# Scores of two or four heads in one bank for the narrow pieces of a causal attention, and the maxima turned after the tenth step's products

**Trace summary.** One profiled execution on the slowest core, in us unless ns is written; L12 is line 12 of the kernel. 1 busy time (PEld: TensorE's weight loads), 2 busy tenths in 40 slices (PEclk: granted clock), 3 DMA queues, 4 the chain that ended last, 5 costly groups with the idle time before them and its releaser, 6 DMA issues. The chain is left out here.

```text
span 1756.9 us, 27876 instructions
## 1 busy us (share of the span) xinstructions
PE 1505.8 (86%) x10048; PEld 1083.1 (62%) x10048; DVE 1101.2 (63%) x2542; ACT 770.8 (44%) x1681; POOL 717.6 (41%) x629
## 2 busy tenths in 40 slices
PE   3528999999974799999989998999963999999996
PEld 2427999999963235435534554444432899999995
DVE  6653455555535878878978799778634654455552
ACT  1122434344422165665656656666642344434341
POOL 2673555555535303500440336030143455555562
PEclk7559999999986699999989999999985999999998
DMA  9337333444224311221121312231112444333441
GB/s 346 118 104 226 94 92 93 97 97 97 25 25 146 118 36 30 84 74 38 40 72 56 117 31 71 75 111 49 33 48 96 121 97 97 94 92 93 97 97 64
DMA packets 129735, 157.79 MB, mean 90 GB/s; under 512 B 15419, under 2 KB 118405, under 8 KB 129488
## 3 DMA queue, kind: packets, MB, share of 16 engines
q1 hardware_dynamic: 104016, 121.70, 21.9%
q0 software_dynamic: 24192, 33.69, 10.0%
q10 hardware_dynamic: 1392, 0.63, 0.1%
HBM read 92.45 MB, written 68.85 MB: 92 GB/s over the span
## 5 line engine op out<-in xcount | busy, mean ns | idle before, releaser
L1011 ACT ACTIVATE PR<-bank 128x512 f32<-128x512 f32 (+3 forms) x768 | 349.9, 491 | 213.5 <-PE bank L1001 155.5
L951 DVE TENSOR_REDUCE MX<-bank 128x1 f32<-128x512 f32 (+3 forms) x608 | 366.0, 656 | 78.3 <-PE bank L940 46.7
L582 DVE CAST HH<-GE 128x512 fp32r<-128x512 f32 x256 | 116.2, 454 | 329.1 <-ACT GE L539 326.6
L668 POOL DMA_INDIRECT token_sum<-YS,GOAL x120 | 198.2, 1652 | 301.2 <-ACT YS L557 251.4
L539 ACT ACTIVATE GE<-bank 128x512 f32<-128x512 f32 x256 | 153.7, 601 | 341.8 <-PE bank L486 329.3
L499 PE MATMUL bank<-W2H,HH 128*128 128x256 f32 x1024 | 291.1, 284 | 8.8 <-DVE HL L584 8.8
L499 PE MATMUL bank<-W2L,HH 128*128 128x256 f32 x1024 | 291.0, 284 | 0.0
L499 PE MATMUL bank<-W2H,HL 128*128 128x256 f32 x1024 | 290.1, 283 | 0.0
L998 PE MATMUL bank<-STQ,STK 99*128 99x512 bf16 (+3 forms) x768 | 248.6, 335 | 17.6 <-ACT PR L1011 13.5
L936 PE MATMUL bank<-STK,STQ 96*128 96x512 bf16 (+3 forms) x768 | 236.8, 345 | 19.9 <-DVE MX L951 15.1
L499 PEld LDWEIGHTS bank<-W2H,HH 128*128 128x128 f32 x1024 | 194.4, 190 | 19.0 <-DVE HL L584 10.7
(11 more groups left out here) (144 smaller groups left out, 2288.7 us busy)
## 6 DMA issues: line engine op xcount, KB each, us to landing
WRAW<-in_L_ffn_w_dram SPq DMA_DIRECT2D x32, 1024.0 KB, 9.0
XR<-expert_rows SPq DMA_DIRECT2D x32, 518.0 KB, 5.1
qk_parts<-PT SPq DMA_DIRECT2D x32, 384.0 KB, 2.6
STQ<-qk_parts SPq DMA_DIRECT2D x192, 64.0 KB, 2.3
STK<-qk_parts SPq DMA_DIRECT2D x192, 64.0 KB, 2.3
expert_rows<-ZERO SPq DMA_DIRECT2D x16, 518.0 KB, 11.3
token_sum<-X SPq DMA_DIRECT2D x8, 1024.0 KB, 6.4
X<-in_L_attn_x_dram SPq DMA_DIRECT2D x4, 1024.0 KB, 15.7
```

The lines of the kernel that those rows point to most:

```text
L582: nc.vector.tensor_copy(HH[:, f % 4, :], GE[:, f % 2, :]).then_inc(s["h_hi"], 1)
L668: nc.gpsimd.indirect_dma_start(out=acc[ph][:, :], out_offset=bass.IndirectOffsetOnAxis(ap=GOAL[:, k, t:t + 1], axis=0), in_=YS[k][:, t, :] ...
L951: nc.vector.tensor_reduce(rows, o, AX.X, ALU.max).then_inc(at["mx_red"], 1)
L1011: nc.scalar.activation(PR[:, n % (2 * GH), 0:cols], STB[n % 2][:, 0:cols], ACT.Exp, scale=SCORE_SCALE).then_inc(at["exp"], 1)
```

**Starting point.**

| what | value |
|---|---|
| median of three runs (lowest to highest) | 1765.4 us (1762.85 to 1766.34) |
| the profiled execution | 1758.81 us, span 1756.9 us |
| TensorE products, VectorE, ScalarE busy in the whole span | 86%, 63%, 44% |
| exponentials of L1011, 480 to 1290 us: 128x512, 384, 256, 128 | 596, 492, 384, 278 ns each |
| score products and mask products of L998 and L1001 in the page | 768 of L998; in the trace 504 records of L1001 |

**Computes.**

```python
scores = jnp.einsum('bhqd,bhkd->bhqk', q, k) / jnp.sqrt(jnp.float32(HEAD_DIM))
causal = jnp.where(jnp.tril(jnp.ones((S, S), jnp.float32)) == 0, -1000000000.0, 0.0)
attn = jax.nn.softmax(scores + causal, axis=-1)
out = jnp.einsum('bhqk,bhkd->bhqd', attn, v)
...
x = x + 0.5 * _L0_ffn_ref(_layernorm(x, axis=-1), ...)
x = x + _L0_attn_ref(_layernorm(x, axis=-1), ...)
x = x + 0.5 * _L0_ffn_ref(_layernorm(x, axis=-1), ...)
```

**Patch.** For pieces of 256 and 128 columns, the scores of two or four heads go side by side into one bank, with one mask product and one exponential over all of them; the counts of `st` and `exp` go by these units. TensorE turns the maxima behind the last score of step 9 rather than behind its first, and VectorE splits them at the end of its step 9, behind the step's jobs, rather than at its start.

```diff
+TOGETHER = [max(1, C // cols) for _, _, _, cols in PIECES]
+EXP_UNITS = [[tuple(range(h, h + n)) for h in range(0, GH, n)] for n in TOGETHER]
+EXP_BEFORE = [sum(len(u) for u in EXP_UNITS[:p]) for p in range(NP_ + 1)]
+EXP_N = EXP_BEFORE[NP_]
+def exp_count(step):
+    return step // NP_ * EXP_N + EXP_BEFORE[step % NP_]
...
-        def score_pe(pe, b, step, h):
+        def score_pe(pe, b, step, k):
...
-            n = step * GH + h
-            pe.wait_ge(at["exp"], STEPS * GH * b + n + 1)
+            n = exp_count(step) + k
+            pe.wait_ge(at["exp"], EXP_BATCH * b + n + 1)
...
-            ins = nc.tensor.matmul(STB[n % 2][:, 0:cols], STK[g % 2][0:ROWS, h, j * P:j * P + P],
-                                   STQ[g % 2][0:ROWS, h, q0:q0 + cols], start=True, stop=not DIAG[p])
+            o = STB[n % 2][:, 0:len(heads) * cols].rearrange("p (h n) -> p h n", n=cols)
+            for i, h in enumerate(heads):
+                ins = nc.tensor.matmul(o[:, i, :], STK[g % 2][0:ROWS, h, j * P:j * P + P],
+                                       STQ[g % 2][0:ROWS, h, q0:q0 + cols], start=(i == 0),
+                                       stop=not DIAG[p] and i == len(heads) - 1, skip_group_check=True)
             if DIAG[p]:
-                ins = nc.tensor.matmul(STB[n % 2][:, 0:P], MASK16[:, :], ID16[:, :], start=False, stop=True)
+                ident16 = ID16[:, :].unsqueeze(1).to_broadcast([P, len(heads), P])
+                ins = nc.tensor.matmul(o[:, :, 0:P], MASK16[:, :], ident16, start=False, stop=True, skip_group_check=True)
...
-            for h in range(GH):
-                n = step * GH + h
...
-                nc.scalar.activation(PR[:, n % (2 * GH), 0:cols], STB[n % 2][:, 0:cols], ACT.Exp,
+            for k, heads in enumerate(EXP_UNITS[p]):
+                n = exp_count(step) + k
...
+                nc.scalar.activation(PR[:, first:first + len(heads), 0:cols],
+                                     STB[n % 2][:, 0:len(heads) * cols].rearrange("p (h n) -> p h n", n=cols), ACT.Exp,
...
         def groups_pe(pe, b, prev, pre):
...
-                for h in range(GH):
-                    score_pe(pe, b, step, h)
-                    if h == 0:
-                        for u in max_ends(b, step, pre, MAX_LAST + 1):
-                            max_turn_pe(pe, *u)
-                    if h == 1:
+                for k, heads in enumerate(EXP_UNITS[step % NP_]):
+                    score_pe(pe, b, step, k)
+                    if 1 in heads:
...
-                    for piece in of_head(pieces, h):
-                        max_pe(pe, *piece)
+                    for h in heads:
+                        for piece in of_head(pieces, h):
+                            max_pe(pe, *piece)
+                for u in max_ends(b, step, pre, MAX_LAST + 1):
+                    max_turn_pe(pe, *u)
...
         def groups_dve(dve, b, prev, pre):
             for step in range(STEPS):
-                for u in max_ends(b, step, pre, MAX_LAST + 1):
-                    max_split_dve(dve, *u)
...
                 for u in max_ends(b, step, pre, MAX_LAST):
                     max_join_dve(dve, *u)
+                for u in max_ends(b, step, pre, MAX_LAST + 1):
+                    max_split_dve(dve, *u)
```

More of the change, by code:

```diff
@@ L68 @@
 STEPS = NG * NP_
+EXP_BATCH = NG * EXP_N
 VW = HD + 1
@@ L878, in next_stack_sync @@
                 return
-            sp.wait_ge(at["st"], (STEPS * b + NP_ * g + (8 if half == 0 else NP_)) * GH)
+            sp.wait_ge(at["st"], EXP_BATCH * b + exp_count(NP_ * g + (8 if half == 0 else NP_)))
             stack_sync(sp, *after(b, g, 2), half)
@@ L988, in max_split_dve @@
             nc.vector.tensor_copy(M3[:, 2, :], MR[:, :]).then_inc(at["m3"], 1)
-        def score_pe(pe, b, step, h):
+        def score_pe(pe, b, step, k):
             g, p = divmod(step, NP_)
             c, j, off, cols = PIECES[p]
-            if p == 0 and h == 0:
+            heads = EXP_UNITS[p][k]
+            if p == 0 and k == 0:
                 pe.wait_ge(at["m_row"], 16 * (4 * b + g + 1))
-            n = step * GH + h
-            pe.wait_ge(at["exp"], STEPS * GH * b + n + 1)
+            n = exp_count(step) + k
+            pe.wait_ge(at["exp"], EXP_BATCH * b + n + 1)
             q0 = c * C + off
-            ins = nc.tensor.matmul(STB[n % 2][:, 0:cols], STK[g % 2][0:ROWS, h, j * P:j * P + P],
-                                   STQ[g % 2][0:ROWS, h, q0:q0 + cols], start=True, stop=not DIAG[p])
+            o = STB[n % 2][:, 0:len(heads) * cols].rearrange("p (h n) -> p h n", n=cols)
[3 more added lines that the diff above has]
+                                       stop=not DIAG[p] and i == len(heads) - 1, skip_group_check=True)
             if DIAG[p]:
-                ins = nc.tensor.matmul(STB[n % 2][:, 0:P], MASK16[:, :], ID16[:, :], start=False, stop=True)
+                ident16 = ID16[:, :].unsqueeze(1).to_broadcast([P, len(heads), P])
+                ins = nc.tensor.matmul(o[:, :, 0:P], MASK16[:, :], ident16, start=False, stop=True, skip_group_check=True)
             ins.then_inc(at["st"], 1)
@@ L1007, in exp_act @@
             act.wait_ge(at["pv"], STEPS * b + step + 1)
-            for h in range(GH):
-                n = step * GH + h
-                act.wait_ge(at["st"], STEPS * GH * b + n + 1)
-                nc.scalar.activation(PR[:, n % (2 * GH), 0:cols], STB[n % 2][:, 0:cols], ACT.Exp,
+            for k, heads in enumerate(EXP_UNITS[p]):
+                n = exp_count(step) + k
+                act.wait_ge(at["st"], EXP_BATCH * b + n + 1)
+                first = step % 2 * GH + heads[0]
+                nc.scalar.activation(PR[:, first:first + len(heads), 0:cols],
+                                     STB[n % 2][:, 0:len(heads) * cols].rearrange("p (h n) -> p h n", n=cols), ACT.Exp,
                                      scale=SCORE_SCALE).then_inc(at["exp"], 1)
-                if h == 2:
+                if 2 in heads:
                     for u in outputs(b, step, 1, prev):
@@ L1019, in value_pe @@
             c, j, off, cols = PIECES[p]
-            pe.wait_ge(at["exp"], 2 + STEPS * GH * b + (step + 1) * GH)
+            pe.wait_ge(at["exp"], 2 + EXP_BATCH * b + exp_count(step + 1))
             if step == 0:
```

**Effect.** Change in run time: -0.2%.

| what | before | after |
|---|---|---|
| median of 20 runs each, us (lowest to highest) | 1765.24 (1757.58 to 1767.61) | 1760.28 (1756.84 to 1765.19) |
| ratio after to before, with its 95% interval | | 0.998 (0.9971 to 0.999) |
| the profiled execution, us | 1758.81 | 1757.50 |
| TensorE, VectorE, ScalarE busy from 610 to 1240 us | 582.8, 512.9, 380.6 | 582.7, 514.1, 365.0 |

The kernel is 5.0 us faster by the medians; by the ratio, which goes by all runs, it is 3.5 us (1.8 to 5.1). The two profiled executions lie only 1.3 us apart, since that of before was among its faster ones; so the profiles are used to place waits, and the medians and ratios to say what they are worth.

A forecast was written before the change was run, and what follows sets the result against it. TensorE was taken as the bound, 93% busy from 610 to 1240 us. With 18 us won and 10 lost, 1765 - 8, of which 6 were kept, gave 1759.5 us, range 1746 to 1771 us.

The forecast's parts named there:

- Where the bound lies: From 610 to 1240 us TensorE is busy 93%; only its standing still, about 47 us, can be won.
- The turn's wait: TensorE's 12.5 us wait for the joined maxima: 11 us won, 2 us more as VectorE's other work precedes the split.
- The merging: Narrow pieces: 4 us won of TensorE's 12.8 us of waits for exponentials, 1 us for dropped instructions.
- What is given back at the slot passages: Two passages where VectorE's slot computation now precedes the split: some 3 us lost at each.
- the row's second transfer: Transfer of the maxima row before the next group's first product: about 1.9 us if no longer than the first, leaving 1.6 spare.
- The passages without side work: Four passages: the transpose moves some 1.3 us behind the tenth step's products, eating the spare time and about 1 us more.
- The way to the other side: Maxima row becomes the limit in most of 15 passages, each losing about 1.5 us more than it gains: 1772 us; slower 0.26.
- The sum: Whole kernel: 18 us won, 10 lost, so 1765 - 8, of which 6 kept: 1759.5 us.

**Why the prediction came out right in time and only partly in its reasons.**

The predicted time was 1759.5 us and the measured one is 1760.3. The main cause of the gain is that TensorE no longer waits for the joined maxima before it can turn them: this wait fell from 12.5 us in 13 cases to 1.5 us in one, and with the turn's move alone the kernel took 1755.4 us against 1763.3 us, a ratio of 0.9954 (0.9934 to 0.9974); on a second chip it was 0.9957 (0.9939 to 0.9976). What stands against it is a new wait: in the whole change TensorE stands for the row of maxima in front of the next group's first product at six of the fifteen passages from one group of heads to the next, 9.7 us in sum, where it stood at none. The total came out near by luck in part: the turn's move won more than was counted and the merging less.

- **Where the bound lies.** Said: TensorE at 93% in the attention, so only its standing still can be won. This held: ScalarE lost 15.6 us of work between 610 and 1240 us, and the merging alone, which spares ScalarE as much, gave a ratio of 0.999 (0.9973 to 1.0006).
- **The turn's wait.** Said: 11 us of the 12.5 are won, and 2 us more because other work of VectorE precedes the split. The first is in the profile, 11.0 us less. The second has no wait of its own to show it, and VectorE's wait for the turn grew from 8.2 to 16.3 us; but the three passages with a projection of the batch before (from group 0 to 1 of batches 1, 2 and 3), where TensorE had not waited for the maxima, became 0.6 us shorter each, which comes near it.
- **The merging, the step that failed.** The prediction counted "4 us of them, and 1 us for the dropped instructions". With the merging alone the wait for exponentials fell by 1.3 us (12.8 to 11.5), the wait for reductions grew by 2.3 us (15.1 to 17.4), and the median lay 1.3 us below the kernel before, not resolved from nothing. The waits for exponentials were mostly at the wide pieces, which the merging doesn't touch: in the profile before, the pieces of 512 and 384 columns had 10.4 of the 12.8 us, and the pieces of 256 and 128 columns the 2.5 us at the end of these lines, less than the 4 that were counted (busy us and mean ns; then the idle time before them, us, and what ended it).

```profile
L998 PE MATMUL bank<-STQ,STK 99*128 99x256 bf16 x124 | 32.4, 287 | 3.2 <-ACT PR L1011 2.0
...
L998 PE MATMUL bank<-STQ,STK 99*128 99x128 bf16 x124 | 26.7, 223 | 0.5 <-ACT PR L1011 0.5
```

Beside the moved turn the merging also came with a wait that had not been counted: TensorE stood for the row for 9.7 and 10.3 us in two profiles of the whole change, and for 5.7 and 5.9 us in two with the turn's move alone.
- **What is given back at the slot passages.** Said: some 3 us at each of two passages, because the slot computation precedes the split and the row of maxima comes late. In the change itself this held. VectorE went from the slots to the split without a wait (it waited for the turn in 14 of 16 cases, and these are the other two), and TensorE stood for 2.34 and 2.36 us in front of the next group's first product. From the first exponential of the tenth step to the first of the next group's second step, the passages became 3.1 and 3.2 us longer in the first profile (11.4 to 14.6). Some 2.0 us of that is the first product's coming later (10.2 in place of 8.3 us behind that start); the rest came with the clock at half behind it, which was not in the sum. One size was off: the row's second transfer was put at about 1.9 us, and where TensorE stood for it in that profile, the product ran 2.1 to 2.5 us behind its issue. And lifting this one cause is no cure. With the split put ahead of the slot computation the row came in good time, but VectorE now stood 1.48 us for the late turn, and TensorE waited 2.27 us for the reductions that VectorE did behind turn, split and slots.
- **What was not foreseen.** In the passages from group 1 to 2 of batches 1 and 2, where VectorE has statistics of a neighbouring batch behind the split, beside a projection, 1.7 and 2.0 us were lost. VectorE stands 1.1 us for the turn there, and splits and statistics come behind it. With the turn moved alone it was 0.6 us each and no fall of the clock; with both parts the clock fell in these two passages in both profiles of the change, but not in that of the kernel with the split put ahead of the slot computation, so the fall is no fixed consequence. Turn and split put back at these two, a third one with statistics and the two slot passages brought these five of the fifteen passages between groups back to the lengths of the merging alone, and the time to 1755.0 us against 1761.0 us for the whole change on the same chip.
- **The passages without side work.** Said: at four passages the spare time and about 1 us more is eaten. With the 0.8 us won at each turn this comes to about no change. In batch 0, the passages from group 0 to 1 and from group 3 to the next batch, which have no side work and no fall of the clock, moved by -0.42 and +0.35 us (-0.50 and +0.54 in the second profile). That is in line with it, as far as two passages can show. The way to the other side that was named, a row that becomes the limit at most of the fifteen passages, did not come: TensorE stood for it at six.
- **The sum.** Said: 13 won and 10 lost by the move, 5 won by the merging. The move was worth more than the 3 us net (about 8 us by itself, 4 to 12 by its intervals) and the merging less; two errors met in the total, and that is luck. For the move, what was given back had been put too high: with it alone TensorE stood for the row for 5.7 and 5.9 us in two profiles, not 10. By the medians the pieces don't add: 8 and 1.3 would be 9.3, and the whole change gave 5.0 and, measured again, 4.7 us. The intervals leave that open: 4 to 12 us for the move, -1 to 5 for the merging, and 4 to 9 for the whole change measured again. The 4 us more of standing for the row would be one part of such a difference; another is the clock at half, whose time in the attention was 33 to 58 us over eight profiles and shifts from run to run. How much each makes was not settled.

**What to carry to other kernels.**

Moving an instruction back behind work that is ready takes a wait off its own engine (here 11.0 us), and can put it on the engine that consumes the result (here 8.1 us) and on what follows from that: look at what that engine has behind the consumer in program order, and move only where it has room. Here the move is good or neutral at most of the fifteen passages from one group of heads to the next, and bad where VectorE has the slot computation or statistics in that step; keeping it off five of them was worth another 6.0 us. Fewer and larger instructions on an engine that mostly waits gave no time clear of the noise here; count only the waits that end at the very instructions which are merged.

**What the runs showed of the hardware.**

An exponential of 512 columns took 596 ns whether it was of one head or of four side by side. And idle stretches of TensorE of at least 1.3 us stood shortly ahead of about half of the clock's falls in the attention (38 of 75 in eight profiles); the others came behind shorter stretches or none, and not every long stretch was followed by a fall: the same passages of one kernel had a fall in one profile and none in the next, which in one passage made 0.8 us (13.9 against 13.1 us behind waits of 1.50 and 1.45 us, from group 2 to 3 of batch 2 in two profiles of the change).
